# An FFN with lora and a Strassen scheme: in the last pair x is added to the lora part, and the products stand in another order

**Trace summary.** One profiled execution on the slowest core, in us unless ns is written; L12 is line 12 of the kernel. 1 busy time (PEld: TensorE's weight loads), 2 busy tenths in 40 slices (PEclk: granted clock), 3 DMA queues, 4 the chain that ended last, 5 costly groups with the idle time before them and its releaser, 6 DMA issues.

```text
span 722.3 us, 10641 instructions
## 1 busy us (share of the span) xinstructions
PE 705.3 (98%) x3385; PEld 590.7 (82%) x3385; DVE 493.6 (68%) x808; ACT 242.0 (34%) x466; POOL 122.7 (17%) x110
## 2 busy tenths in 40 slices
PE   5999999999999999999999999999999999999996
PEld 5876888888888888888888878888888888888885
DVE  3899567575575674674757897776777677776772
ACT  4347244254352362342533832221122222221120
POOL 1600000000000000000000023233323333333332
PEclk9999999999999999999999999999999999999999
DMA  8986584672864743532452746666677767666642
GB/s 256 256 260 190 174 243 152 198 217 103 232 209 136 228 160 117 166 118 59 146 175 110 275 153 196 219 214 222 230 233 234 233 233 218 232 213 219 209 136 100
DMA packets 101034, 138.61 MB, mean 192 GB/s; under 512 B 18794, under 2 KB 70002, under 8 KB 98290
## 3 DMA queue, kind: packets, MB, share of 16 engines
q1 hardware_dynamic: 100640, 137.85, 59.8%
q10 hardware_dynamic: 338, 0.07, 0.0%
HBM read 82.32 MB, written 55.57 MB: 191 GB/s over the span
## 4 chain that ended last, share of the span: by engine, by line
PE 85%; DVE 6%; issue 4%; DMA 2%; SPq 1%; ACT 1%; POOL 1%; POOLq 0%; DVEq 0%; ACTq 0%
PE x_ps L1317 21%; PE w_ps L1317 15%; PE x_ps L1254 11%; PE h_ps L1220 11%; PE x_ps L1220 11%; PE w_ps L1254 8%; PE y_ps L1195 7%; DVE tb_l L771 1%; PE w_ps L1305 1%; DMA down_raw<-in_L_ffn_lora_down_dram 1%; DVE blk L774 1%; DMA blkx<-in_x_dram 1%; SPq L305 1%; DVE ba_l L771 1%; POOL blk L499 1%
## 5 line engine op out<-in xcount | busy, mean ns | idle before, releaser
L499 POOL TENSOR_TENSOR blk<-blk,blkx 128x512 f32<-128x512 f32 x64 | 98.6, 1542 | 292.3 <-DVE blk L774 219.3
L774 DVE TENSOR_TENSOR blk<-w_ps,blk 128x512 f32<-128x512 f32 x96 | 66.0, 689 | 66.4 <-PE w_ps L1254 32.1
L1317 PE MATMUL x_ps<-tb_h,ba_h 128*128 128x512 f32 x256 | 100.1, 391 | 1.3 <-DVE blk L774 0.8
L1317 PE MATMUL x_ps<-tb_l,ba_h 128*128 128x512 f32 x256 | 99.6, 389 | 0.0
L1317 PE MATMUL x_ps<-tb_h,ba_l 128*128 128x512 f32 x256 | 99.6, 389 | 0.0
L531 ACT ACTIVATE ba_h<-bs 128x512 fp32r<-128x512 f32 x64 | 38.0, 626 | 123.3 <-DVE bs L771 123.3
L1317 PE MATMUL w_ps<-tb_h,ba_h 128*128 128x512 f32 x192 | 74.8, 390 | 0.0
L1317 PE MATMUL w_ps<-tb_h,ba_l 128*128 128x512 f32 x192 | 74.7, 389 | 0.0
L1317 PE MATMUL w_ps<-tb_l,ba_h 128*128 128x512 f32 x192 | 74.7, 389 | 0.0
L774 DVE TENSOR_TENSOR blk<-x_ps,blk 128x512 f32<-128x512 f32 x64 | 42.5, 683 | 36.5 <-PE x_ps L1317 36.5
L786 DVE TENSOR_REDUCE ysum<-y_full 128x8 f32<-128x512 f32 x64 | 41.6, 681 | 36.1 <-ACT y_full L531 36.1
(11 more groups left out here) (96 smaller groups left out, 1374.9 us busy)
## 6 DMA issues: line engine op xcount, KB each, us to landing
x_sb<-in_x_dram SPq DMA_DIRECT2D x32, 512.0 KB, 4.4
y_dram<-y_full SPq DMA_DIRECT2D x64, 256.0 KB, 2.9
yb<-y_dram SPq DMA_DIRECT2D x32, 512.0 KB, 7.5
blkx<-in_x_dram SPq DMA_DIRECT2D x32, 512.0 KB, 7.1
out_dram<-blk SPq DMA_DIRECT2D x64, 256.0 KB, 3.9
r_dram<-blk SPq DMA_DIRECT2D x56, 256.0 KB, 2.4
blk<-r_dram SPq DMA_DIRECT2D x14, 1024.0 KB, 6.8
t_dram<-st SPq DMA_DIRECT2D x16, 448.0 KB, 3.8
```

What stands on the lines that cost most here:

```text
L499: pool.tensor_tensor(blk[p % 3][:, b, :], blk[p % 3][:, b, :], blkx[:, h, n, :], ALU.add).then_inc(x_added, 1)
L774: nc.vector.tensor_tensor(dst, a, b, ALU.add).then_inc(done, 1)
L1317: mm = nc.tensor.matmul(bank, ba[s][n][:, k, :], tb[w][n][:, k, :], start=(first and k == 0 and i == 0), stop=(k == 3 and i == 2), skip_gr ...
```

**Old kernel.**

- time, median of 3 runs: 723.44 (723.24 to 724.33)
- the profiled execution's own time: 724.77
- its span: 722.3
- PE busy: 705.3 (98%)
- PEld busy: 590.7 (82%)
- DVE busy: 493.6 (68%)
- ACT busy: 242.0 (34%)
- POOL busy: 122.7 (17%)
- granted TensorE clock, mean: 0.999 of full speed

**Task.**

```python
def _L0_cond_ref(x, weights, condition):      # x (64, 64, 1024), 16 matrices of 64x64
    W = weights[condition]
    return jnp.einsum('bct,bcd->bdt', x, W)

def _L0_ffn_ref(x, W_org, lora_down, lora_up, lora_keys, Wq):   # E, R = 8, 64; all else 1024, K 128
    base = jnp.einsum('bsi,oi->bso', x, W_org)
    q = jnp.einsum('bi,ki->bk', x.mean(axis=1), Wq)
    scores = jnp.einsum('bk,ek->be', q, lora_keys) / math.sqrt(K)
    coeffs = jax.nn.softmax(scores, axis=-1)
    h = jnp.einsum('bsi,eir->bser', x, lora_down)
    delta = jnp.einsum('be,bser,ero->bso', coeffs, h, lora_up)
    return base + delta

x = x + _L0_ffn_ref(_L0_cond_ref(x, L0_cond_weights, itok), ...)
```

**Change tried.** For the last pair alone, x is loaded into a buffer of its own (blkz) three pairs ahead. GpSimd adds it to the lora part in blk (add_xz) during the pair before: blocks 0 and 2 after its first addition for that pair, blocks 3 and 1 after its second. VectorE waits for these additions in place of the load of the lora part, and the four stores of the last pair wait for VectorE. GpSimd's four additions to the completed blocks of the last pair are gone. The low part for P6 of the last pair is made ahead of the taking of P1. TensorE does P6, P2, P5, P7, P3, P4 in the last pair, and VectorE's end_o11 stands after the taking of P6.

```diff
@@ -109,6 +109,8 @@
         yb_at = [[198656, 155648], [24576, 53248]]
         yb = [[at(f"yb_{p}{c}", yb_at[p][c], [P, 4, 2, P]) for c in range(2)] for p in range(2)]
         blkx = at("blkx", 45056, [P, 2, 2, N])
+
+        blkz = at("blkz", 202752, [P, 2, 2, N])
 
         blk = [at(f"blk_{n}", (182272, 190464, 16384)[n], [P, 4, N]) for n in range(3)]
         spot = [202752]
@@ -166,6 +168,8 @@
         yb_loaded = [sem(f"yb_loaded_{p}") for p in range(2)]
         r_loaded = [sem(f"r_loaded_{i}") for i in range(3)]
         xb_loaded = [sem(f"xb_loaded_{h}") for h in range(2)]
+        xz_loaded = sem("xz_loaded")
+        xz_added = sem("xz_added")
         out_stored = [sem(f"out_stored_{i}") for i in range(3)]
         cw_ready = sem("cw_ready")
 
@@ -348,8 +352,18 @@
             def load_xb(p, h):
                 sp.dma_start(blkx[:, h, :, :].rearrange("p n s -> p (n s)"), x_rows[pair(p), h]).then_inc(xb_loaded[h], 16)
 
+            def load_xz():
+
+                sp.wait_ge(g_ready, EC * NQ)
+                sp.dma_start(blkz[:, :, :, :].rearrange("p h n s -> p h (n s)"),
+                             x_rows[pair(NP - 1)].rearrange("h q s -> q h s")).then_inc(xz_loaded, 16)
+
             def store_out(p, b, added):
-                sp.wait_ge(x_added, 4 * p + added)
+                if p + 1 < NP:
+                    sp.wait_ge(x_added, 4 * p + added)
+                else:
+
+                    sp.wait_ge((o11_ready, o12_ready, o21_ready, o22_ready)[b], NP)
                 h, n = b // 2, b % 2
                 sp.dma_start(out_rows[pair(p), h][:, n * N:(n + 1) * N], blk[p % 3][:, b, :]).then_inc(out_stored[p % 3], 16)
 
@@ -461,11 +475,13 @@
                     load_yb(p + 2, 0)
                     load_yb(p + 2, 1)
                 store_out(p, 1, 3)
-                if p + 1 < NP:
+                if p + 2 < NP:
                     load_xb(p + 1, 0)
                 store_out(p, 2, 4)
-                if p + 1 < NP:
+                if p + 2 < NP:
                     load_xb(p + 1, 1)
+                if p == NP - 4:
+                    load_xz()
             for i in range(3):
                 sp.wait_ge(out_stored[i], 64 * ((NP - 1 - i) // 3 + 1))
 
@@ -491,6 +507,14 @@
                 pool.wait_ge(down_hi, n + 1)
                 pool.tensor_tensor(down_piece(1, n), raw_piece(n), down_piece(0, n),
                                    ALU.subtract).then_inc(down_lo[n], 1)
+
+            def add_xz(b):
+
+                p = NP - 1
+                pool.wait_ge(r_loaded[p % 3], 16 * ((p - 2) // 3 + 1))
+                pool.wait_ge(xz_loaded, 16)
+                pool.tensor_tensor(blk[p % 3][:, b, :], blk[p % 3][:, b, :], blkz[:, b // 2, b % 2, :],
+                                   ALU.add).then_inc(xz_added, 1)
 
             def add_x(p, b, ready):
                 h, n = b // 2, b % 2
@@ -519,9 +543,15 @@
             for q in range(NQ - 1):
                 for m in range(2 if q == 0 else 0, 4):
                     turn_cw(4 * (q + 1) + m)
-            for p in range(NP):
+            for p in range(NP - 1):
                 add_x(p, 0, o11_ready)
+                if p == NP - 2:
+                    add_xz(0)
+                    add_xz(2)
                 add_x(p, 3, o22_ready)
+                if p == NP - 2:
+                    add_xz(3)
+                    add_xz(1)
                 add_x(p, 1, o12_ready)
                 add_x(p, 2, o21_ready)
 
@@ -985,8 +1015,10 @@
                 if p < 2:
 
                     dve.wait_ge((c11_ready, c12_ready, c21_ready, c22_ready)[b], NP - 1 + p)
-                else:
+                elif p + 1 < NP:
                     dve.wait_ge(r_loaded[p % 3], 16 * ((p - 2) // 3 + 1))
+                else:
+                    dve.wait_ge(xz_added, (1, 4, 2, 3)[b])
                 add(blk[p % 3][:, b, :], x_ps[:, p % 2, :], blk[p % 3][:, b, :], ready)
 
             def end_o11(p):
@@ -1148,11 +1180,13 @@
             split_t(P5, 7)
             for p in range(NP):
                 if p > 0:
-                    b_lo_sum(p, P6, 1)
+                    if p + 1 < NP:
+                        b_lo_sum(p, P6, 1)
                     b_lo_sum(p, P7, 2)
                 b_sum_4(p)
                 b_lo_sum(p, P5, 0)
-                end_o11(p)
+                if p + 1 < NP:
+                    end_o11(p)
                 if p == 0:
                     take_b(p, 2, P6, b2_ready)
                     split_t(P3, 8)
@@ -1161,6 +1195,8 @@
                     if p + 1 < NP:
                         b_lo_block(p + 1, P1, 0, 0)
                     take_b(p, 2, P6, b2_ready)
+                if p + 1 == NP:
+                    end_o11(p)
                 b_lo_sum(p, P3, 3)
                 b_lo_block(p, P4, 1, 1)
                 take_b(p, 3, P5, b4_ready)
@@ -1172,6 +1208,8 @@
                     b_sum_2(p + 1)
                     b_sum_3(p + 1)
                     b_lo_block(p + 1, P2, 0, 1)
+                    if p + 2 == NP:
+                        b_lo_sum(p + 1, P6, 1)
 
                     take_b(p + 1, 0, P1, b1_ready)
                 take_b(p, 1, P3, o12_ready)
@@ -1396,12 +1434,18 @@
                 up_4(j1)
             base_1(0)
             for p in range(NP):
-                base_2(p)
-                base_6(p)
-                base_7(p)
-                base_5(p)
                 if p + 1 < NP:
+                    base_2(p)
+                    base_6(p)
+                    base_7(p)
+                    base_5(p)
                     base_1(p + 1)
+                else:
+
+                    base_6(p)
+                    base_2(p)
+                    base_5(p)
+                    base_7(p)
                 base_3(p)
                 base_4(p)
```

More of the change, by code:

```diff
@@ L987, in take_b @@
                     dve.wait_ge((c11_ready, c12_ready, c21_ready, c22_ready)[b], NP - 1 + p)
+                elif p + 1 < NP:
+                    dve.wait_ge(r_loaded[p % 3], 16 * ((p - 2) // 3 + 1))
                 else:
-                    dve.wait_ge(r_loaded[p % 3], 16 * ((p - 2) // 3 + 1))
+                    dve.wait_ge(xz_added, (1, 4, 2, 3)[b])
                 add(blk[p % 3][:, b, :], x_ps[:, p % 2, :], blk[p % 3][:, b, :], ready)
```

**Outcome.** About level: a run takes 0.25% less time than it did.

| | before | after |
|---|---|---|
| time, median of 7 runs | 723.81 (723.24 to 725.64) | 722.07 (721.25 to 723.07) |
| ratio to before | | 0.9975, 95% interval 0.9965 to 0.9985 |
| the profiled execution's own time | 724.77 | 723.07 |
| its span | 722.3 | 721.3 |

Between the two medians lie 1.74 us, 0.24%; the ratio, which is taken over all runs and is not the quotient of the medians, says 0.25%. Its interval runs from 0.15% to 0.35%, so the kernel is faster, but "by over 0.2%" is the likely case and not a certain one.

What follows compares the result with a forecast made beforehand. TensorE, busy for 98% of the span, was taken to bound the whole kernel, the last pair too. From 723.44, minus 1.34 (end), minus 0.9 (inside the pair), plus 0.4 (lost at its start) gave 721.6 us, range 720.9 to 722.6.

Steps and rivals of the forecast that it cites:

- The end is shorter by 1.34, GpSimd's step with its wait.: After the last product: the last store waits for VectorE alone, no longer for GpSimd adding x; minus 1.34 us.
- P7 put between P5 and P3 hides VectorE's taking of P5, worth 0.9.: Inside the last pair: TensorE's 0.78 wait ahead of P3 is hidden, P3 and P4 move forward by about 0.9.
- GpSimd's two additions fall on VectorE's sums at the start of the pair and cost 1.1 each, P6's low part 0.6 more; TensorE stands for up to 0.5 and about 0.4 is lost.: Start of the last pair: VectorE's taking of P1 is 2.8 later, up to 0.5 past P6's need; about 0.4 lost.
- VectorE, late, can also hold up P5.: Start of the last pair: late VectorE can delay P5 by some tenths through the taking of P6.
- The sum, 1.84 less than 723.44, which is 721.6.: Whole kernel: 723.44 - 1.34 - 0.9 + 0.4 = 721.6 us.
- The way to the other side, delays of VectorE that eat both gains: Start of the last pair: P6 and P5 both over a microsecond late, both gains eaten, ending at 723.8.

**Why the prediction was right.**

Counted from the first matmul of the last product ahead of the last pair (P4 of pair 14), in microseconds, one profile for each kernel:

| kernel | to the last matmul's start | VectorE's last step to the end | P4 to the end of the span |
|---|---|---|---|
| before | 19.90 | 4.86 | 25.19 |
| the whole change | 19.47 | 3.61 | 23.51 |
| x added ahead alone | 19.93 | 3.59 | 23.95 |
| the new order alone | 18.81 | 4.95 | 24.19 |
| the change, less two additions of x | 18.81 | 3.58 | 22.82 |
| the change, P6's low part at its old place | 23.00 | 3.59 | 27.01 |

In the kernel with x added ahead alone the products stand in the old order; in that with the new order alone GpSimd still adds x behind the last product; the fifth leaves out GpSimd's additions of x to blocks 3 and 1, those that stand at the start of the last pair. Where two kernels do the same part, these readings agree within 0.03 inside the pair and within 0.09 at the end. The last four kernels were timed beside the kernel before, which took 723.16 there.

The main cause of the 1.74 us is the shorter end: the last store waits for VectorE and no longer for an addition of GpSimd behind it, and that took 4.86 - 3.61 = 1.25 off the end. The rest is a net gain of 19.90 - 19.47 = 0.43 inside the last pair: the new order is worth 1.09 there, and 0.66 of it are lost again at the start of the pair. Together they are 1.68 by the two traces, beside 1.74 by the medians.

1. *The end is shorter by 1.34, GpSimd's step with its wait.* Right: the profiles show 1.25 with the whole change, and with x added ahead alone the same short end (3.59) while nothing inside the pair got shorter. That kernel took 722.24 against 723.16, ratio 0.9985 (0.9976 to 0.9995); the interval, 0.4 to 1.7, holds the 1.25. The last store's transfer did not take the gain back: from the end of the last addition to the end of the span are 2.83 before and 2.92 after, and these 0.09 are what is missing from the 1.34.

2. *P7 put between P5 and P3 hides VectorE's taking of P5, worth 0.9.* Right, and a little more: with the new order alone the products came without a gap, the stretch was 1.09 shorter, and that kernel took 722.18 against 723.16, ratio 0.9988 (0.9979 to 0.9998). The 1.09 is in the trace of before: 0.94 between P5 and P3 above one product's 2.72, and 0.15 more because P3 itself, restarting after the wait, took 2.87. The second part is what the prediction left out; it counted the delay of P3's first matmul alone.

3. *GpSimd's two additions fall on VectorE's sums at the start of the pair and cost 1.1 each, P6's low part 0.6 more; TensorE stands for up to 0.5 and about 0.4 is lost.* Right in its mechanism and in VectorE's 2.8, short in what it cost TensorE. With the whole change the two steps took 1.78 each instead of 0.68, VectorE took P1 2.8 later against P4 than before (2.47 after the start of P4, before 0.33 ahead of it), and P6 started 0.48 late. The loss was 0.66 in all, as P6 (2.85) and P5 (2.76) also ran a little longer than 2.72. With these two additions taken out and all else kept, the loss was gone, 18.81 instead of 19.47, and the kernel took 720.47 against 723.16. Neither the additions nor the low part would stop TensorE alone. With the low part in the same early place and x added at the end, P6 had no gap. With the additions and the low part behind the taking of P1, that taking started 1.87 after P4 and was over before P4 ended. VectorE had room for the 2.2 of the additions, and for the 0.6 of the low part, but not for both. The Trainium skill says in "GPSIMD Engine Reference", section "Key points", that GpSimd shares its SBUF interfaces with VectorE and contends with VectorE's instructions that have two SBUF inputs. The trace agrees: the two steps that were stretched from 0.68 to 1.78 have both inputs in SBUF.

4. *VectorE, late, can also hold up P5.* This did not happen: P5 followed P2 without a wait, with VectorE's taking of P6 done about 0.2 before it (706.36, and P5 starts at 706.57).

5. *The sum, 1.84 less than 723.44, which is 721.6.* The traces give 1.68 and the medians 1.74. That this is so near has some luck in it, as the parts missed in both directions: 1.25 for 1.34 at the end, 1.09 for 0.9 gained inside the pair, 0.66 for 0.4 lost there. The time itself, 722.07, is 0.47 over the 721.6. Of this 0.10 come from the change, and 0.37 from the kernel before, whose median was 723.44 in three runs and 723.81 in the seven beside the result.

The way to the other side, delays of VectorE that eat both gains, exists and needs only one step more. (The prediction has it end at 723.8; by its own sum two gains eaten give 723.44.) With P6's low part left at its old place TensorE stood for 2.30 at the start of the pair and in the profiled execution then ran most of P6 at half the clock, and the kernel took 724.58 against 723.16, ratio 1.0013 (1.0004 to 1.0023). Even its four fastest of ten times, 722.9 to 723.72, are no gain on 723.16. So the step forward of that one low part, 0.68 long, decides whether the new order pays: it must come before VectorE's additions from the banks, since P6 is now first.

Two things stay open. The first matmul of P4 of pair 14 starts at 697.11 and 697.79 in the profiles of before and of the whole change, and between 695.85 and 696.48 in the other four, which were taken together and hold both kernels with x added ahead and one without. So the start seems to go with the occasion and not with the change; what moves it was not looked for. The difference is as large as the effect, and is why each comparison above is made from P4 on. And the ten times of the kernel with the late low part fall into four of 722.9 to 723.72 and six of 724.38 to 725.31. It would fit that the clock fell only in the six: the two middles are 1.71 apart, and the slow clock cost the profiled one of the six 1.5. The mean granted clock of each run fits too, with 0.999 to 1.000 in the four and 0.997 to 0.999 in the six, where 3.2 at half clock are 0.002 of the span. But runs of the kernel before have 0.998 to 1.000 as well, and none of the four was profiled, so this is not shown.

**What to carry to other kernels.**

An addition that stands between the last result and the last store costs nearly its full length at the end (1.27 of the 1.34 here). If it can be done on an operand beforehand, it may cost nothing there: with x added ahead and nothing else changed, the end was 1.27 shorter and the stretch before it as long as ever (19.93 beside 19.90). Before a step is moved to another engine's idle time, see which steps of the neighbour run there and whether the next product waits for them: the two additions cost VectorE 2.2, of which TensorE felt nothing when a product stood between, and 0.66 when none did and a low part stood in their way too. For a change of a quarter of a per cent, count from the last instruction that both kernels share, and not from the start of the span.

**What the runs showed of the hardware that was not expected.**

- VectorE's addition of a PSUM bank to a block was not stretched by GpSimd. After the change it took 0.69 at 692.55, wholly beside GpSimd's pair of additions (690.76 to 693.29, 2.53 for two), and neither was longer than alone (0.69 for VectorE's, 1.26 for one of GpSimd's). VectorE's two-input steps in SBUF beside the same kind of addition went from 0.68 to 1.78, and GpSimd's pair from 2.53 to 3.44.

```profile
692.55 0.69 DVE L804 TENSOR_TENSOR blk<-x_ps,blk 128x512 f32<-128x512 f32 x1 [2.89 <-PE x_ps L1355]
```

- A short stand of TensorE cost more than its length though the granted clock was 1.00 in the product behind it: after 0.78 the next product took 2.87 in the kernel before and 2.90 with x added ahead alone, after 0.32 it took 2.85 with the whole change, instead of 2.72.
- With P6's low part at its old place, in one profile: after a stand of 2.30 the granted clock stayed at 1.00 for about 1.1 of new work and only then fell to 0.51, for about 3.2; that cost 1.5 on top of the wait. The Trainium skill, "TensorE: Matmul & The Clock Gate", section "What's actually happening", has the array at 1.2 GHz when it has been idle and at 2.4 GHz when busy. The trace agrees in the two levels; the fall itself came when TensorE was at work again.
